# The two weight products of a graph convolution: fp32 operands in place of f16 pairs

### What does this kernel compute?

```python
A_hat = A_norm * dinv[:, None] * dinv[None, :]
agg = jnp.einsum('nm,bmd->bnd', A_hat, features)      # features = layernorm(x)
x = agg.reshape(-1, d)                                # 8192 x 128
h = jax.nn.relu(_batchnorm(x @ W1.T + b1, g1, be1))   # 128 -> 256: the first product
out = h @ W2.T + b2                                   # 256 -> 128: the second product
out = _batchnorm(out, g2, be2)
# then: x + out, layernorm, shared FFN plus the top 2 of 8 experts, all with exact gelu
```

### Which lines change?

The weights are kept as fp32 (`w1t`, `w2t`), unscaled; both products take fp32 operands, two matmuls a tile each. ScalarE's cast and VectorE's subtraction of the aggregate are gone, and so are VectorE's cast and the subtractions of VectorE and GpSimd on the relu. The eviction of the second product moves from ScalarE to VectorE. The aggregation keeps its f16 parts. Declarations are cut from the diff.

```diff
@@ scalar
-            nc.scalar.activation(w1t_hi[:, :], bank[6][:, 0:H], ACT.Copy, scale=WSCALE).then_inc(prep_hi, 1)
-            nc.scalar.activation(w2t_hi[:, :], bank[6][:, H:2 * H], ACT.Copy, scale=WSCALE).then_inc(prep_hi, 1)
+            nc.scalar.activation(w1t[:, :], bank[6][:, 0:H], ACT.Copy).then_inc(prep_hi, 1)
+            nc.scalar.activation(w2t[:, :], bank[6][:, H:2 * H], ACT.Copy).then_inc(prep_hi, 1)
-            def agg_high(u, t):
-                act.wait_ge(agg_f, t + 1)
-                nc.scalar.activation(agg_hi[u], aggf[u], ACT.Copy).then_inc(agg_h, 1)
                     nc.scalar.activation(hpre[:, ds(g * TOK + t * T, T)], bank[2 + 2 * u + g][:, :], ACT.Identity,
-                                         bias=vec[:, g:g + 1], scale=1.0 / WSCALE).then_inc(up1_out, 1)
+                                         bias=vec[:, g:g + 1]).then_inc(up1_out, 1)
             def relu(u, t):
-                wait_alone(act, c_lo, t + 1, act_tick)
-                wait_alone(act, c_lo2, t + 1, act_tick)
+                wait_alone(act, c_mm, t + 1, act_tick)
...
-            def second_out(u, t):
-                wait_alone(act, c_mm, t + 1 + RING, act_tick)
-                nc.scalar.activation(out2[:, ds(t * T, T)], bank[u][:, :], ACT.Identity,
-                                     bias=vec[:, 6:7], scale=1.0 / WSCALE).then_inc(c_out, 1)
-            relu(0, 0)
-            relu(1, 1)
-            with act.Fori(0, NT // 2 - 1) as i:
+            with act.Fori(0, NT // 2) as i:
                 for u in range(2):
-                    relu(u, 2 * i + u + 2)
-                    second_out(u, 2 * i + u)
-            second_out(0, NT - 2)
-            second_out(1, NT - 1)
+                    relu(u, 2 * i + u)
@@ gpsimd
-            with pool.Fori(0, NT // 2) as i:
-                for u in range(2):
-                    pool.wait_ge(c_hi, 2 * i + u + 1)
-                    pool.tensor_tensor(hr_lo[u][:, T:], hr[u][:, T:], hr_hi[u][:, T:], ALU.subtract).then_inc(c_lo2, 1)
@@ vector
-            v.wait_ge(prep_hi, 3)
-            stt(w1t_lo[:, :], bank[6][:, 0:H], WSCALE, w1t_hi[:, :], ALU.mult, ALU.subtract)
-            stt(w2t_lo[:, :], bank[6][:, H:2 * H], WSCALE, w2t_hi[:, :], ALU.mult, ALU.subtract).then_inc(prep_ready, 1)
...
-            def agg_low(u, t, wait_free):
+            def agg_out(u, t, wait_free):
                 v.wait_ge(agg_done, t + 1)
                 if wait_free:
                     v.wait_ge(up1_done, 2 * t - 2)
                 tt(aggf[u], bank[u][:, :], dinvrow[:, u * T:(u + 1) * T], ALU.mult).then_inc(agg_f, 1)
-                v.wait_ge(agg_h, t + 1)
-                tt(agg_lo[u], aggf[u], agg_hi[u], ALU.subtract).then_inc(agg_l, 1)
...
-            def c_low(u, t):
-                v.wait_ge(c_relu, 2 * t + 2)
-                v.wait_ge(c_mm, t + 1)
-                nc.vector.tensor_copy(hr_hi[u], hr[u]).then_inc(c_hi, 1)
-                v.wait_ge(c_hi, t + 1)
-                tt(hr_lo[u][:, 0:T], hr[u][:, 0:T], hr_hi[u][:, 0:T], ALU.subtract).then_inc(c_lo, 1)
+            def second_out(u, t):
+                v.wait_ge(c_mm, t + 1 + RING)
+                ts(out2[:, ds(t * T, T)], bank[u][:, :], vec[:, 6:7], None, ALU.add).then_inc(c_out, 1)
...
-            c_low(0, 0)
-            c_low(1, 1)
+            second_out(0, 0)
             with v.Fori(0, NT // 2 - 1) as i:
                 for u in range(2):
-                    c_low(u, 2 * i + u + 2)
+                    second_out(1 - u, 2 * i + u + 1)
                     c_stats(2 * i + u)
+            second_out(1, NT - 1)
@@ tensor
             def first_product(u, t, free):
-                pe.wait_ge(agg_l, t + 1)
+                pe.wait_ge(agg_f, t + 1)
...
-                    three_pass(bank[2 + 2 * u + g][:, :], (w1t_hi[:, w], w1t_lo[:, w]), (agg_hi[u], agg_lo[u]),
-                               True, True).then_inc(up1_done, 1)
+                    mm(bank[2 + 2 * u + g][:, :], w1t[:, w], aggf[u], start=True, stop=True).then_inc(up1_done, 1)
...
-                    pe.wait_ge(c_lo, t + 1 + RING)
-                    pe.wait_ge(c_lo2, t + 1 + RING)
+                    pe.wait_ge(c_relu, 2 * t + 2)
                     pe.wait_ge(c_out, t + 1)
                     for g in range(HG):
                         w = slice(g * P, (g + 1) * P)
-                        r = (hr_hi[u][:, g * T:(g + 1) * T], hr_lo[u][:, g * T:(g + 1) * T])
-                        ins = three_pass(bank[u][:, :], (w2t_hi[:, w], w2t_lo[:, w]), r, g == 0, g == HG - 1)
+                        ins = mm(bank[u][:, :], w2t[:, w], hr[u][:, g * T:(g + 1) * T], start=g == 0, stop=g == HG - 1)
                     ins.then_inc(c_mm, 1)
```

More of the change, by code:

```diff
@@ L148, in build @@
         aggf = [misc[:, 1024 + 512 * u:1536 + 512 * u] for u in range(2)]
-        mh = misc[:, 2048:3072].bitcast(f16)
-        agg_hi = [mh[:, 1024 * u:1024 * u + 512] for u in range(2)]
-        agg_lo = [mh[:, 1024 * u + 512:1024 * u + 1024] for u in range(2)]
         dinvrow = misc[:, 3072:4096]
@@ L156, in build @@
         hr = [misc[:, 1024 * u:1024 * u + 1024] for u in range(2)]
-        mc = misc[:, 2048:4096].bitcast(f16)
-        hr_hi = [mc[:, 2048 * u:2048 * u + 1024] for u in range(2)]
-        hr_lo = [mc[:, 2048 * u + 1024:2048 * u + 2048] for u in range(2)]
         pay = [region1[:, 9216:9216 + PB * RW], misc[:, 0:PB * RW], store[:, 0:PB * RW], store[:, PB * RW:HB * RW]]
@@ L174, in build @@
         gw2 = sb("gw2", H)
-        w1t_hi, w1t_lo = sb("w1t_hi", H, f16), sb("w1t_lo", H, f16)
-        w2t_hi, w2t_lo = sb("w2t_hi", H, f16), sb("w2t_lo", H, f16)
+        w1t, w2t = sb("w1t", H), sb("w2t", H)
         vrows = sb("vrows", P)
@@ L237, in build @@
         prep_hi = sem("prep_hi")
-        prep_ready = sem("prep_ready")
         adj_eye = sem("adj_eye")
@@ L245, in build @@
         xn_f, xn_h, xn_l = sem("xn_f"), sem("xn_h"), sem("xn_l")
-        agg_done, agg_f, agg_h, agg_l = sem("agg_done"), sem("agg_f"), sem("agg_h"), sem("agg_l")
+        agg_done, agg_f = sem("agg_done"), sem("agg_f")
         up1_done, up1_out = sem("up1_done"), sem("up1_out")
         bn_ready, scale_in, wr_cut = sem("bn_ready"), sem("scale_in"), sem("wr_cut")
-        c_relu, c_hi, c_lo, c_lo2, c_mm, c_out = (sem(n) for n in ("c_relu", "c_hi", "c_lo", "c_lo2", "c_mm", "c_out"))
+        c_relu, c_mm, c_out = (sem(n) for n in ("c_relu", "c_mm", "c_out"))
         y_done, y_t, x2_done = sem("y_done"), sem("y_t"), sem("x2_done")
@@ L424, in _ @@
         def _(pool):
-            pool.sem_inc(c_lo2, RING)
             pool.memset(ident[:, :], 0.0).then_inc(pool_made, 1)
@@ L543, in _ @@
         def _(act):
-            act.sem_inc(c_out, RING)
             act.sem_inc(gelu_done, FC)
@@ L583, in _ @@
                 nc.scalar.activation(dinvrow[:, h * T:(h + 1) * T], bank[6 + h][:, :], ACT.Copy).then_inc(act_s, 1)
-            agg_high(0, 0)
             def aggregated(b, more=True):
-                agg_high(1, 2 * b + 1)
                 hidden_out(0, 2 * b)
@@ L590, in aggregated @@
                     xn_high(b + 2)
-                agg_high(0, 2 * b + 2)
                 hidden_out(1, 2 * b + 1)
@@ L595, in _ @@
             aggregated(BATCH - 2, False)
-            agg_high(1, NT - 1)
             hidden_out(0, NT - 2)
@@ L753, in _ @@
             v.sem_inc(y_out, RING4)
-            for ring in (c_lo, x2_done, lg_out, ffn_out):
+            for ring in (c_out, x2_done, lg_out, ffn_out):
                 v.sem_inc(ring, RING)
-            v.wait_ge(prep_hi, 3)
-            stt(w1t_lo[:, :], bank[6][:, 0:H], WSCALE, w1t_hi[:, :], ALU.mult, ALU.subtract)
-            stt(w2t_lo[:, :], bank[6][:, H:2 * H], WSCALE, w2t_hi[:, :], ALU.mult, ALU.subtract).then_inc(prep_ready, 1)
             def at_low(c):
@@ L858, in _ @@
             v.wait_ge(act_s, 2)
-            agg_low(0, 0, False)
-            agg_low(1, 1, False)
+            agg_out(0, 0, False)
+            agg_out(1, 1, False)
             normalise(2)
@@ L864, in _ @@
             hidden_stats(0)
-            agg_low(0, 2, True)
+            agg_out(0, 2, True)
             group_stats(3)
@@ L869, in aggregated @@
                 hidden_stats(2 * b - 1)
-                agg_low(1, 2 * b + 1, True)
+                agg_out(1, 2 * b + 1, True)
                 if more:
@@ L875, in aggregated @@
                     normalised_low(b + 2)
-                agg_low(0, 2 * b + 2, True)
+                agg_out(0, 2 * b + 2, True)
             with v.Fori(1, BATCH - 2) as b:
@@ L880, in _ @@
             hidden_stats(NT - 3)
-            agg_low(1, NT - 1, True)
+            agg_out(1, NT - 1, True)
             hidden_stats(NT - 2)
@@ L1280, in _ @@
             pe.wait_ge(diagd_done, 1)
-            pe.wait_ge(prep_ready, 1)
+            pe.wait_ge(prep_hi, 3)
             for h in range(2):
```

### What did one profiled run look like?

How to read it: one execution, slowest core, us unless ns; L and a number is a source line. 1 busy time by engine, 2 the same in 40 slices (tenths; PEclk the granted TensorE clock), 3 DMA queues, 4 the chain that set the end, 5 groups by cost and what they waited for, 6 DMA issues and landing times.

```text
span 669.8 us, 17163 instructions
## 1 busy us (share of the span) xinstructions
PE 529.7 (79%) x4929; PEld 382.8 (57%) x4929; DVE 466.5 (70%) x1101; ACT 356.8 (53%) x684; POOL 341.7 (51%) x298
## 2 busy tenths in 40 slices
PE   5939759999366448689896937999999399999991
PEld 3514324444122326577664725998888279898990
DVE  2977888764599897776858624777777257777781
ACT  3712122332497528538474815776766167677770
POOL 4425599100266041047444761676667517667774
PEclk9959888999799756979998978999999889999996
DMA  7930134700700000012116526999999157667740
GB/s 264 311 133 31 35 124 157 238 16 0 297 0 0 0 1 2 1 47 103 60 57 223 184 95 138 230 214 211 216 194 216 43 112 133 140 135 127 133 102 1
DMA packets 100341, 79.12 MB, mean 118 GB/s; under 512 B 49258, under 2 KB 90659, under 8 KB 100275
## 3 DMA queue, kind: packets, MB, share of 16 engines
q1 hardware_dynamic: 90962, 56.99, 34.5%
q0 software_dynamic: 9312, 21.26, 11.9%
HBM read 34.04 MB, written 36.72 MB: 106 GB/s over the span
## 4 chain that ended last, share of the span: by engine, by line
PE 32%; issue 20%; POOL 10%; DVE 9%; ACT 6%; DMA 2%; SPq 2%; ACTq 1%; POOLq 0%; DVEq 0%
PE bank L1232 9%; PE bank L1231 8%; PE bank L1233 8%; PE bank L1368 4%; POOL first_rows L511 4%; POOL result L528 2%; POOL store L501 2%; DVE st L929 2%; ACT region L702 2%; ACT region L650 2%; PE bank L1331 1%; DVE store L924 1%; PE bank L1454 1%; ACT region L660 1%; DVE region L965 1%
## 5 line engine op out<-in xcount | busy, mean ns | idle before, releaser
L1231 PE MATMUL bank<-region 128*128 (+3 forms) x1256 | 299.2, 262 | 44.2 <-DMA region<-first_rows 14.2
L1232 PE MATMUL bank<-region 128*128 (+3 forms) x1256 | 302.8, 262 | 0.2
L1233 PE MATMUL bank<-region 128*128 (+3 forms) x1256 | 301.6, 261 | 0.0
L702 ACT ACTIVATE region<-bank,vec 128x256 f32<-128x256 f32 x312 | 130.3, 470 | 100.7 <-PE bank L1233 75.7
L1231 PEld LDWEIGHTS bank<-region 128*128 128x128 f16 (+1 forms) x1256 | 124.2, 99 | 78.0 <-issue 51.8
L1177 DVE TENSOR_TENSOR region<-region 128x512 f16<-128x512 f32 x156 | 108.2, 693 | 83.7 <-ACT region L711 75.6
L1233 PEld LDWEIGHTS bank<-region 128*128 128x128 f16 (+1 forms) x1256 | 124.7, 99 | 28.9 <-issue 3.5
L1232 PEld LDWEIGHTS bank<-region 128*128 128x128 f16 (+1 forms) x1256 | 124.3, 99 | 28.3 <-issue 3.9
L519 POOL DMA_INDIRECT second_rows<-store x78 | 80.9, 1037 | 51.4 <-DVE store L1199 32.5
L528 POOL DMA_INDIRECT result<-store x78 | 81.6, 1046 | 48.6 <-DVE store L1199 27.2
L511 POOL DMA_INDIRECT first_rows<-store,idx x48 | 50.3, 1047 | 35.7 <-DVE store L1117 22.9
(11 more groups left out here) (205 smaller groups left out, 786.3 us busy)
## 6 DMA issues: line engine op xcount, KB each, us to landing
store<-first_rows SPq DMA_DIRECT2D x39, 260.0 KB, 4.2
store<-second_rows SPq DMA_DIRECT2D x39, 132.0 KB, 2.2
weights_cut<-wprep SPq DMA_DIRECT2D x9, 512.0 KB, 3.0
region<-weights_cut SPq DMA_DIRECT2D x1, 4608.0 KB, 14.5
region<-in_adj SPq DMA_DIRECT2D x8, 512.0 KB, 7.5
store<-in_x SPq DMA_DIRECT2D x8, 512.0 KB, 8.1
first_rows<-trash SPq DMA_DIRECT2D x15, 260.0 KB
second_rows<-trash SPq DMA_DIRECT2D x15, 260.0 KB
```

The source lines that it names most:

```text
L702: nc.scalar.activation(h32[:, 2 * T * u + c * TR:2 * T * u + (c + 1) * TR], bank[2 * u + c // 2][:, c % 2 * TR:(c % 2 + 1) * TR], ACT.Gelu ...
L1231: mm(o, lh, rh, start=start, stop=False)
L1232: mm(o, lh, rl, start=False, stop=False)
L1233: return mm(o, ll, rh, start=False, stop=stop)
```

### What were the times without the change?

| | |
|---|---|
| median of three runs | 673.61 us |
| the profiled execution | 671.53 us, span 669.8 us |
| TensorE busy in the span | 529.7 us (79%), 4929 matmuls |
| VectorE busy | 466.5 us (70%) |
| ScalarE busy | 356.8 us (53%) |
| GpSimd busy | 341.7 us (51%) |
| mean granted TensorE clock | 0.909 |
| first relu of the second stage starts | 176.83 us |
| last statistics of the second stage end | 219.68 us |

### Faster or slower?

Run time went down by 2.5%.

The changed kernel took 655.23 us in the median of four runs (654.73 to 655.50), against 672.17 us (670.24 to 674.39) for the kernel before in the same comparison. The ratio is 0.9746, 95% interval 0.9725 to 0.9767: 17 us faster.

A forecast was written before the change was run, and what follows sets the result against it. It took VectorE (66 to 106 us), then TensorE, to bound the first product, and GpSimd's subtraction at 2.29 us a tile the second. 673.6 - 4 - 8.4 - 0.5 = 661 us, range 653 to 668.

The forecast's parts named there:

- first stage: First product, 44 to 171 us, counted from TensorE's first aggregation to the first relu; forecast to gain 4 us net.
- second stage: Second product, 177 to 219 us, counted from the first relu to the end of its last statistics; forecast to gain 8.4 us.
- TensorE pays 0.43 us more per tile and product: Both products: two fp32 matmuls take 1.72 us a tile where six f16 matmuls took 1.29 us.
- VectorE sets the pace between 66 and 106 us, and the subtraction with its wait is 1.4 us of its chain per tile: First product: TensorE waited 13.0 us for VectorE's f16 subtraction; this and its wait for ScalarE's cast, about 1.4 us, go.
- By the sixth tile the stage is 8 us ahead: First product: with VectorE's subtraction and its wait gone, an estimated lead of 8 us by the sixth tile.
- Ten tiles bound by TensorE give back 4.3 us: End of the first product: some ten tiles paced by TensorE each lose 0.43 us, leaving 4 us net gain.
- The second stage gains 8.4 us: Second product: about 1.8 us a tile instead of 2.29, 34.6 us against 43 from relu to last statistics.
- Two subtractions at the very start, 0.5 us: Start of the kernel: two subtractions go as well, gaining 0.5 us at most.
- The way to the other side: Clock stays 0.50 through second product, 55 us instead of 31.5, no first-stage gain: about 688 us; slower by over 0.5%: 0.07.

### Why was the prediction right, and which term was mis-sized?

The prediction was 661 us, range 653 to 668, with 0.87 on faster; measured were 655.2 us. The main cause of the 17 us: VectorE was the late engine of the first stage, because its operations were stretched while GpSimd worked beside it and because it had a subtraction to make for every tile; TensorE, the busiest engine, waited for it. Either was enough: the subtraction left out alone made the stage 13.0 us shorter, GpSimd's weight work cut alone 14.5. The change takes the subtraction away. TensorE then waited 0.9 us instead of 13.0 and kept its full clock (1.00 instead of 0.83, mean from 66 to 106 us), and the stage fell from 132.4 to 121.6 us. As a sum on TensorE: 12.1 us of waits less, 16 x 0.43 = 6.9 us of matmul time more, which leaves 5.6 of the 10.8 us for the clock. In its three stretches at half clock, 77.0 to 80.4, 87.3 to 90.7 and 97.6 to 104.4 us, the kernel before had its f16 matmuls 0.43 us apart instead of 0.216, in all 5.2 us more. The other two comparisons, in which TensorE's work is unchanged, leave as much: 13.0 - 7.8 = 5.2 us with the subtraction left out, 14.5 - 9.1 = 5.4 with GpSimd quiet. The second stage fell from 42.9 to 36.5 us, because GpSimd's subtraction no longer paces it and VectorE took an eviction from ScalarE.

The total came closer than its parts. The first stage gained 6.8 us more than forecast; the second gained 2.0 less, and the part behind them took 2.0 more. That these partly cancelled is luck.

- "TensorE pays 0.43 us more per tile and product." Held. Records of the fp32 products stand 0.43 us apart, four of them, a tile's product, make 1.72 us, against 1.29 for six f16 matmuls. The Trainium skill says the same in "FP8 and Floating Point Precision", TensorE Precision Notes: true fp32 is four passes through the array. This trace agrees: 4 x 0.216 us is 0.86 us, one fp32 matmul of 512 columns.
- "VectorE sets the pace between 66 and 106 us, and the subtraction with its wait is 1.4 us of its chain per tile." Held, and it is the cause. With the f16 passes kept and only the subtraction left out, TensorE's work unchanged, the first stage fell to 119.4 us and the kernel took 660.1 us. With the first product alone in fp32 it fell to 121.4 us and the kernel took 661.8 us.
- "By the sixth tile the stage is 8 us ahead." This is the term that was mis-sized: the sixth tile's first product started at 108.83 us before and at 94.23 after, 14.6 us ahead. From its third normalisation to its eviction for that tile (61.31 to 103.47 us before, with the last subtraction, 59.08 to 88.39 after) VectorE's chain became 42.2 - 29.3 = 12.9 us shorter. Four subtractions with their waits for the cast make 7.2 of it. The other 5.7 are operations that did not change and ran shorter: eight normalisations 6.12 us before, 2.17 after. With GpSimd's weight work cut away from the kernel before, with all subtractions still made, they took 2.16 us too, and the first stage fell from 132.4 to 117.9 us. GpSimd was not less busy in the changed kernel (33.7 us against 31.2 from 66 to 106 us). The fourth normalisation now met its 128x8 operation and not its work on the weights, and the fifth was stretched to 3.92 us, at a time when VectorE was no longer late. All 64 normalisations were busy for 26.0 us before, 23.7 after and 17.4 with GpSimd quiet. In all four kernels with GpSimd's full work and without the subtraction, the fourth took 2.17 us, in both with it 6.1: it is no scatter, but nothing in the estimate foresaw it. The estimate had moved the start of these operations and kept their lengths, and it had no term for the clock, which the shorter waits gave back.
- "Ten tiles bound by TensorE give back 4.3 us." In direction held: the lead of 14.6 us was 11.6 at the first relu, 3.0 given back. The stage as a whole gained 10.8 us where the prediction had 4. That the fp32 form itself costs shows where TensorE sets the pace: from one tile's product to the next it is 6.90 us in the changed kernel and 6.47 in the one before, 0.43 apart. With GpSimd's work cut in both kernels, the fp32 one is 2.2 us slower in this stage (1.1 at the first relu).
- "The second stage gains 8.4 us." It gained 6.4. The pace came out at 1.91 us a tile and not 1.8: the chain shows two tiles of fp32 matmuls, 3.71 us, and 0.12 of hand-over, 3.82 together. Four records at 0.43 are 1.72 us. The rest fits the round of one of the two relu buffers: four records, 1.98 us from the first start to the last end, 0.20 until ScalarE starts, 1.52 for its two relu operations, and 0.13 until TensorE starts, which is 3.83 us for two tiles. With 0.11 us more a tile than forecast, 16 tiles make 1.8 of the 2.0 us. No kernel with a third buffer was run, so that the buffers set this pace is not shown. The low clock at the start cost about what was set down: the first eight records took 6.10 us, later ones 3.71, 2.4 us less. The prediction also did not say that removing GpSimd's subtraction alone leaves ScalarE, relu and eviction together, at 2.2 us a tile. With the eviction put back on ScalarE the stage took 39.6 us and the kernel 656.4, against 36.5 and 655.2.
- "Two subtractions at the very start, 0.5 us." Not shown. The first aggregation started 0.8 us earlier after, but with the start as it was before it came at 44.07 us, and with the start as changed at 44.53: the scatter is as large as the term.
- The way to the other side, a clock that stays at 0.50 (1.2 GHz) through the second stage, did not come: it was at 1.00 (2.4 GHz) from 172 us on, once TensorE had been busy for some 5 us after a pause of 7.0.

Why GpSimd stretches VectorE is seen in single instructions. In the kernel before, one of the eight normalisations took 2.295 us where the shortest took 0.328; it ended about when a GpSimd subtraction of 2.13 us did, that had begun at 90.68 us. The Trainium skill, "SBUF — State Buffer", Who interferes with whom, says that the two engines share one pair of ports, which is held for a whole instruction, so that the later one stands still until the earlier is done. The trace agrees for the subtraction of 2.35 us, which ended 0.55 us after a GpSimd operation that had begun before it (97.62 to 99.75 us). For the normalisation of 2.295 us the end fits, but its record starts at 90.59 us, 0.08 before GpSimd's. And for others it does not agree: the first two of the eight took 0.35 us each from 87.77 us on, while GpSimd's operation of 86.52 to 89.30 us ran. That it is the ports and not another thing between the two engines no run here shows.

Open is a difference of 2 us behind the two stages: from the last statistics to the end it was 450.1 us before and 452.1 after, and between 449.4 and 452.9 in the six kernels that made part of the change or cut GpSimd's weight work, though none changes that part. Whole runs of the kernel before lie up to 4.2 us apart, so it may be scatter. The gains of the two products taken alone, 9.4 and 6.0 us, make 15.4 of the 17; the rest is within the same scatter.

### What carries over to other kernels?

When an engine is busy all the time and another waits for it, ask first whether its operations have their usual length: here the same eight instructions took nearly three times as long beside GpSimd, and taking GpSimd's work away gave more in the stage (14.5 us) than the change did (10.8). A form that costs the busiest engine more can still win if it takes work off the engine that is late, and it loses as soon as that engine is no longer late (by 1.1 to 2.2 us in the first stage with GpSimd quiet). A wait of the busiest engine can cost more than it lasts: here about 5 us of slower clock came on top of 13.0 us of waits. And when a pacing step is removed, add up what the next engine has per tile: relu and eviction on ScalarE were at 2.2 us right behind the 2.29 that were removed.

### What did the runs show of the hardware?

- An fp32 matmul of 128x512 runs at 0.86 us in a stream at full clock, four times the 0.216 us of an f16 one; each of its two records loads weights for 0.19 us, against 0.10 for the f16 one, and this is hidden.
- VectorE operations of 0.33 us grow to 2.3 us while GpSimd works on 128x1024 tiles (1.0 to 3.7 us an operation); beside its 128x8 operations of 1.6 us eight of them took 2.17 us, their usual time. With GpSimd's weight work cut the longest of the 64 normalisations took 0.65 us.
- TensorE's granted clock was at 0.50 from 77.0 to 80.4, 87.3 to 90.7 and 97.6 to 104.4 us in the kernel before, and at 1.00 throughout this stretch in the kernel after, where the waits were gone. Of all eight kernels only the two whose waits came to 13.0 and 15.1 us fell below 1.00 from 66 to 106 us (0.83 and 0.87); the others, with 0 to 5.2 us of waits, stood at 1.00.
- With GpSimd quiet the DMA moved 197 GB/s in the window from 66 to 106 us against 101 before, and VectorE's operations were short all the same: here it was not the transfers that stretched them.
